# A different order of GpSimd's work in a row-attention kernel: bo behind the shift of x, the reciprocal deviation between og and og_lo, z row by row

## The chip, the cores and the metric

One core of one Trainium2 chip runs the kernel. The metric is the device time of one execution in microseconds (us), the median of a few executions. A profile is one further execution under the hardware profiler.

## What is computed

`x` is a tensor of 1 x 256 x 256 x 256 (rows s, columns i, channels C). It is group-normalised over all positions (32 groups of 8 channels), and then goes through gated self-attention within every column i, over the 256 rows s, with 8 heads of 32:

```python
m  = group_norm(x)                                # 32 groups
mu, var = mean(m, -1), var(m, -1)                 # per token
z  = (m - mu) * rsqrt(var + 1e-5) * ln_w + ln_b
q, k, v = z @ wq.T, z @ wk.T, z @ wv.T            # 8 heads of 32
gate = sigmoid(z @ wg.T + bg)
logits = q k^T / sqrt(32), masked                 # per column, head: 256 x 256
o  = softmax(logits) v * gate
out = x + (o @ wo.T + bo)
```

## The kernel before, in words

The program is written engine by engine, with semaphores between them; every engine works through a fixed order that is written out by hand. A first part folds the layer-norm weights into the matrices and reads x once for the group statistics. Then comes a loop over 128 pairs of columns. The body of pair p works on the attention of columns 2p ("even") and 2p+1 ("odd") and prepares later pairs meanwhile: x is scaled for pair p+3, z is made, transposed and multiplied into q and k for pair p+2, v and the gate are made for pair p+1, and the output of pair p-1 is finished.

TensorE, in the body of pair p: for each of four units of the even column it takes the natural scores of the odd column (`run_sm`, L838, of which only the row maxima are used), the transposed scores of the even column (`run_st`, L851) and one job (v or gate of pair p+1). Then come the transpose of the maxima, output job 0 of pair p-1, the weighted sum (L866), the key sums (L881); then the odd column: transposed scores in four units with the two `zt` jobs (transposes of z, L781, for pair p+2) behind the first, output job 1, q jobs, k job 0, weighted sum, key sums, k job 1. The transposed scores of a unit lie in one set of PSUM banks, so `run_st` of a unit waits until ScalarE's exponential of the unit before has read them (`s_exp`). Row by row the same is true of the natural scores and VectorE's maxima (`neg_max`, L615).

ScalarE, in order, for the odd column: exponentials 0 to 3 (L453) with drains of zt and q between them, the shift rows sent by DMA, the drain of k job 0, `og_hi` of the even column (L469, which needs `og` from GpSimd), the drain of k job 1, and then exponential 0 of the next pair's even column. `og_hi` of the odd column stands in the next pair, ahead of exponential 0 of its odd column.

VectorE takes the maxima, reciprocals, gates and second halves of the drains. At the end of the body of p it takes the row statistics of pair p+3 (L601, behind `shift_x`), and next the maxima of the following pair.

GpSimd has ten kinds of work, all elementwise on SBUF:

- `scale_x`, `shift_x` (L350, L356): x of pair p+3 times the group scale, plus the group shift, into `xn`. There is one `xn`, so `scale_x` waits for the transposes of the pair before (`s_filled["zt"]`), and SyncE loads the next x behind `scale_x` (`s_affine`).
- `make_z` (L364 to L373): reciprocal deviation by a power (L364, L366), then z = (xn - mean) * rstd, two instructions over the four rows of 256.
- `add_keys` (L399), two per column: the first needs exponential 1 of the column, the second exponential 3 (`s_exp`).
- `normalise` (L387): og = og_raw * 1/sum, when `rsum_all` has come by DMA; `og_lo` (L391): og minus its rounded half, when ScalarE's `og_hi` is done.
- `add_bo` (L379): bo onto the residual copy of x, when SyncE's load of it has landed. VectorE adds the output onto it a pair later.

SyncE's queue issues in a fixed order too: store of an output, half of the stacked k, rsum of the odd column, the other half, the residual, rsum of the even column, x (behind `scale_x`), the mask row and the stacked q (behind the drain of q job 1, L635).

Of the kernel before, what the change touches and what calls it, by code (L numbers as in the profile page):

```python
# [7 lines left out]
ALU = mybir.AluOpType  # L8
# [3 lines left out]
P = 128  # L12
# [20 lines left out]
def build_msa(nc, x, mask, ln_w, ln_b, wq, wk, wv, wg, bg, wo, bo, out):  # L33
    _, S, I, C = x.shape
    HD = wq.shape[0]
    NQ = S // P
# [9 lines left out]
    LAST = 2 * PAIRS - 1  # L46
# [10 lines left out]
    with ctx:  # L57
        def sb(name, shape, dt=F32):
            return ctx.enter_context(nc.sbuf_tensor(name, shape, dt))

        def sem(name):
            return ctx.enter_context(nc.semaphore(name))

        ident = sb("ident", [P, P])
        mean_mat = sb("mean_mat", [P, P])
        minus_half = sb("minus_half", [P, 4])
        ln_eps = sb("ln_eps", [P, 4])
        ones_col = sb("ones_col", [P, 32])
        wait_carrier = sb("wait_carrier", [P, 1])
# [51 lines left out]
        xn = sb("xn", [P, NQ * 2, C])  # L121
        row_stats = sb("row_stats", [P, NQ * 2, 6])
        row_mv = sb("row_mv", [P, NQ * 2, 2])
        row_rstd = sb("row_rstd", [P, NQ * 2])
# [45 lines left out]
        s_row_rstd = sem("s_row_rstd")  # L170
        s_z = sem("s_z")
# [24 lines left out]
        def over_pairs(eng, body):  # L196

            body(0, 0, 0, True, 9)
            body(1, 0, 1, False, 9)
            with eng.Fori(0, PAIRS // 2 - 3) as u:  # L200
                body(2 * u + 2, u + 1, 0, False, 9)
                body(2 * u + 3, u + 1, 1, False, 9)
            body(PAIRS - 4, PAIRS // 2 - 2, 0, False, 3)
            body(PAIRS - 3, PAIRS // 2 - 2, 1, False, 2)
            body(PAIRS - 2, PAIRS // 2 - 1, 0, False, 1)
            body(PAIRS - 1, PAIRS // 2 - 1, 1, False, 0)
# [112 lines left out]
        @block.gpsimd  # L319
        def _(pool):  # L320
            chain = [0]

            def link(ins):
                chain[0] += 1
                ins.then_inc(s_pool, 1)
                pool.wait_ge(s_pool, chain[0])

            link(nc.gpsimd.memset(ident[:, :], 0.0))
            link(nc.gpsimd.affine_select(out=ident[:, :], in_=ident[:, :], compare_op=ALU.not_equal, fill=1.0,
                                         base=0, pattern=[[-1, P]], channel_multiplier=1))  # L330
            nc.gpsimd.memset(mean_mat[:, :], 1.0 / P).then_inc(s_stored[0], 1)
            nc.gpsimd.memset(ln_eps[:, :], LN_EPS).then_inc(s_stored[1], 1)
            nc.gpsimd.memset(ones_col[:, :], 1.0)
            link(nc.gpsimd.memset(pick[:, :, :], 0.0))
            for j in range(4):
                nc.gpsimd.memset(pick[:, j, :].rearrange("p (r k) -> p r k", k=4)[:, :, j:j + 1], 1.0)
            nc.gpsimd.memset(minus_half[:, :], -0.5).then_inc(s_const, 1)

            pool.wait_ge(s_gn_var, 1)
            link(nc.gpsimd.tensor_scalar(gn_var[:, :], gn_var[:, :], GN_EPS, None, ALU.add))  # L340
            nc.gpsimd.tensor_tensor(gn_rstd[:, :], gn_var[:, :],
                                    minus_half[:, 0:1].to_broadcast([P, GROUPS]), ALU.pow).then_inc(s_gn_rstd, 1)
            pool.wait_ge(s_gn_rows, 1)

            def scale_x(pair):
                pool.wait_ge(s_x, 16 * (pair + 1))
                if not (isinstance(pair, int) and pair == 0):
                    pool.wait_ge(s_filled["zt"], 2 * pair)
                rows = gn_scale_row[:, :].unsqueeze(1).to_broadcast([P, NQ * 2, C])
                nc.gpsimd.tensor_tensor(xn[:, :, :], xt[:, :, :, :].rearrange("p q i c -> p (q i) c"), rows, ALU.mult)\  # L350
                         .then_inc(s_affine, 1)

            def shift_x(pair):
                pool.wait_ge(s_affine, 2 * pair + 1)
                shifts = gn_shift_row[:, :].unsqueeze(1).to_broadcast([P, NQ * 2, C])
                nc.gpsimd.tensor_tensor(xn[:, :, :], xn[:, :, :], shifts, ALU.add).then_inc(s_affine, 1)  # L356

            def affine(pair):
                scale_x(pair)
                shift_x(pair)  # L360

            def make_z(pair):
                pool.wait_ge(s_row_stats, pair + 1)
                nc.gpsimd.tensor_tensor(row_rstd[:, :], row_mv[:, :, 1], ln_eps[:, :], ALU.add).then_inc(s_row_rstd, 1)  # L364
                pool.wait_ge(s_row_rstd, 2 * pair + 1)
                nc.gpsimd.tensor_tensor(row_rstd[:, :], row_rstd[:, :], minus_half[:, :], ALU.pow)\  # L366
                         .then_inc(s_row_rstd, 1)
                pool.wait_ge(s_row_rstd, 2 * pair + 2)
                rows = [P, NQ * 2, C]
                nc.gpsimd.tensor_tensor(xn[:, :, :], xn[:, :, :], row_mv[:, :, 0:1].to_broadcast(rows), ALU.subtract)\  # L370
                         .then_inc(s_z, 1)
                pool.wait_ge(s_z, 2 * pair + 1)
                nc.gpsimd.tensor_tensor(xn[:, :, :], xn[:, :, :], row_rstd[:, :].unsqueeze(2).to_broadcast(rows), ALU.mult)\  # L373
                         .then_inc(s_z, 1)

            def add_bo(pair, half, par):
                pool.wait_ge(s_xres[par], 16 * (half + 1))
                rows = xb[:, par].rearrange("p q i c -> p (q i) c")
                nc.gpsimd.tensor_tensor(rows, rows, bo_row[:, :].unsqueeze(1).to_broadcast([P, NQ * 2, C]), ALU.add)\  # L379
                         .then_inc(s_xb, 1)  # L380

            def normalise(c, b):
                if not (isinstance(c, int) and c == 0):
                    pool.wait_ge(s_og_lo, c)
                pool.wait_ge(s_rsum_loaded, 16 * (c + 1))
                pool.wait_ge(s_og_raw, c + 1)
                nc.gpsimd.tensor_tensor(og[:, :, :], og_raw[:, :, :], rsum_all[:, b], ALU.mult).then_inc(s_og, 1)  # L387

            def og_lo(c, b):
                pool.wait_ge(s_og_hi, c + 1)  # L390
                nc.gpsimd.tensor_tensor(ogt[b][1][:, :, :], og[:, :, :], ogt[b][0][:, :, :].bitcast(F32), ALU.subtract)\  # L391
                         .then_inc(s_og_lo, 1)

            def add_keys(c, m):

                pool.wait_ge(s_exp, 4 * c + 2 * m + 2)
                if not (isinstance(c, int) and c == 0):
                    pool.wait_ge(s_sums, c)
                nc.gpsimd.tensor_tensor(key_sums[:, m, :, :], probs[:, m, 0, :, :], probs[:, m, 1, :, :], ALU.add)\  # L399
                         .then_inc(s_key_sums, 1)  # L400

            affine(0)
            make_z(0)
            affine(1)
            make_z(1)
            affine(2)

            def body(pair, half, par, first, left):
                if left >= 2:
                    make_z(pair + 2)  # L410
                add_keys(2 * pair, 0)
                add_keys(2 * pair, 1)
                if not first:
                    normalise(2 * pair - 1, 1)
                    og_lo(2 * pair - 1, 1)
                add_bo(pair, half, par)

                add_keys(2 * pair + 1, 0)
                if left >= 3:
                    scale_x(pair + 3)  # L420
                add_keys(2 * pair + 1, 1)
                if left >= 3:
                    shift_x(pair + 3)
                normalise(2 * pair, 0)
                og_lo(2 * pair, 0)

            over_pairs(pool, body)
            normalise(LAST, 1)
            og_lo(LAST, 1)

# [308 lines left out]
        def _(pe):  # L739
            pe.wait_ge(s_const, 1)  # L740
            pe.wait_ge(s_w_folded, 1)
            for n, name in enumerate("qkvgo"):
                for k in range(NC):
                    for m in range(NM):
                        last = nc.tensor.transpose(psum[:, n, k * HD + m * P:k * HD + (m + 1) * P],
                                                   w_nat[name][:, m, k * P:(k + 1) * P], ident[:, :])
                last.then_inc(s_w_transposed, 1)
            for a in range(MT):
                for q in range(NQ):
                    last = nc.tensor.transpose(psum[:, 5, a * S + q * P:a * S + (q + 1) * P],  # L750
                                               mask_bias[:, q, a * P:(a + 1) * P], ident[:, :])
            last.then_inc(s_w_transposed, 1)
            for m in range(NM):
                last = nc.tensor.matmul(psum[:, 6, m * P:(m + 1) * P], bias["v"][:, m:m + 1].to_broadcast([P, P]),
                                        ident[:, :], start=True, stop=True)
# [12 lines left out]
            def run_job(kind, number, pair, dp, par):  # L768

                at = pair + dp  # L770
# [4 lines left out]
                held[bank] = (kind, number, dp)  # L775
                ps = job_psum[bank]
                if kind == "zt":
                    pe.wait_ge(s_z, 2 * at + 2)
                    for i in range(2):
                        for q in range(NQ):  # L780
                            last = nc.tensor.transpose(ps[:, i * S + q * P:i * S + (q + 1) * P],  # L781
# [183 lines left out]
```

## Time and profile before

| | |
|---|---|
| median of 3 executions | 4237.41 us (4236.38 to 4243.47) |
| profiled execution, its own time | 4232.33 us |
| span of the profiled core | 4230.5 us |
| TensorE matmul busy | 3866.6 us (91%) |
| TensorE weight load busy | 3226.7 us (76%) |
| VectorE busy | 3157.8 us (75%) |
| ScalarE busy | 1822.5 us (43%) |
| GpSimd busy | 3409.4 us (81%) |

The span is the time from the first to the last instruction of the profiled execution; its own time is what the same execution took as the metric counts it. Busy time is the union of an engine's instructions. TensorE appears as two rows, the weight loads (PEld) and the matmuls (PE), which overlap. A matmul's end is modelled, so its busy time is an upper reading; starts are better marks than ends there.

### The profile page before, as it was taken

To read this page: it belongs to the slowest core of one execution; us is meant where nothing else is said; L and a number is where in the kernel's file an instruction comes from. 1 tells how busy PE (TensorE), PEld (TensorE's weight loads), DVE (VectorE), ACT (ScalarE), POOL (GpSimd) and SP (SyncE) were. 2 spreads that over 40 slices of the span, in tenths; PEclk is the share of its full clock that TensorE was granted. 3 is DMA by queue.
4 is the path that set the end of the run, shared out by engine and by line. 5 is a ranking of instruction groups with operands and counts; after the bars stand their busy time and mean duration, and the time that the engine had idled before them with its cause. 6 is when DMAs were issued, how large, how long until landed. Compare 5 with 4: busy or idle time off the path is not lost.

```text
span 4230.5 us, 105520 instructions
## 1 busy us (share of the span) xinstructions
PE 3866.6 (91%) x36896; PEld 3226.7 (76%) x36896; DVE 3157.8 (75%) x6351; ACT 1822.5 (43%) x2305; POOL 3409.4 (81%) x1937
## 2 busy tenths in 40 slices
PE   0039999999999999999999999999999999999997
PEld 0037888888888888888888888888888888888886
DVE  7947777777777777777777777777777777777775
ACT  0014444444444444444444444444444444444443
POOL 0038888888888888888888888888888888888886
PEclk6569999999999999999999999999999999999999
DMA  7826666666676666666666666666666666676664
GB/s 301 358 63 174 172 185 169 185 169 185 167 187 171 181 178 178 179 173 186 168 184 170 182 172 181 178 175 181 173 186 168 185 170 186 167 184 173 182 177 123
DMA packets 439286, 764.39 MB, mean 181 GB/s; under 512 B 69452, under 2 KB 108492, under 8 KB 437196
## 3 DMA queue, kind: packets, MB, share of 16 engines
q1 hardware_dynamic: 394200, 742.98, 63.6%
q10 hardware_dynamic: 45056, 21.00, 1.8%
q8 instruction: 19, 0.31, 0.0%
q14 instruction: 11, 0.09, 0.0%
HBM read 272.70 MB, written 84.16 MB: 84 GB/s over the span
## 4 chain that ended last, share of the span: by engine, by line
SPq 24%; PE 19%; issue 18%; POOL 17%; DMA 12%; DVE 8%; ACTq 1%; ACT 1%; POOLq 0%; DVEq 0%
SPq L244 13%; SPq L252 7%; DMA rsum_all<-rsum_rows 6%; PE psum L789 6%; POOL key_sums L399 5%; PE psum L851 4%; PE psum L838 4%; DMA qs<-shift 4%; POOL xn L356 3%; POOL xn L350 3%; POOL og L387 3%; POOL og_lo L391 3%; DMA xs<-in_x_dram 2%; PE psum L810 2%; SPq L257 2%
## 5 line engine op out<-in xcount | busy, mean ns | idle before, releaser
L615 DVE TENSOR_REDUCE neg_max<-psum 128x2 f32<-128x512 f32 x2048 | 1301.8, 678 | 58.6 <-PE psum L838 43.0
L453 ACT ACTIVATE probs<-psum 128x1024 f32<-128x1024 f32 x1024 | 1048.9, 1024 | 660.1 <-PE psum L851 658.9
L399 POOL TENSOR_TENSOR key_sums<-probs 128x1024 f32<-128x1024 f32 x512 | 1221.5, 2397 | 13.1 <-ACT probs L453 11.7
L838 PE MATMUL psum<-ks,qs 97*128 97x256 f32 x4096 | 705.4, 290 | 38.8 <-DVE neg_max L615 14.0
L851 PE MATMUL psum<-qs,ks 99*128 99x256 f32 x4096 | 688.4, 290 | 38.5 <-DMA qs<-shift 30.7
L838 PEld LDWEIGHTS psum<-ks,qs 97*128 97x128 f32 x4096 | 599.2, 190 | 122.1 <-DVE neg_max L615 74.4
L851 PEld LDWEIGHTS psum<-qs,ks 99*128 99x128 f32 x4096 | 558.1, 190 | 89.9 <-DMA qs<-shift 59.3
L469 ACT ACTIVATE og_hi<-og 128x512 fp32r<-128x512 f32 x256 | 161.7, 632 | 1054.0 <-POOL og L387 1054.0
L866 PE MATMUL psum<-probs,v 128*32 128x256 f32 x8192 | 496.7, 383 | 1.2 <-issue 1.2
L379 POOL TENSOR_TENSOR xb<-xb,bo_row 128x1024 f32<-128x1024 f32 x128 | 308.0, 2406 | 221.1 <-DMA xb<-in_x_dram 221.1
L391 POOL TENSOR_TENSOR og_lo<-og,og_hi 128x512 fp32r<-128x512 f32 x256 | 328.3, 1282 | 189.9 <-ACT og_hi L469 189.9
L657 DVE RECIPROCAL rsum<-psum 128x128 f32<-128x128 f32 x256 | 243.8, 952 | 246.2 <-PE psum L881 246.2
L601 DVE BATCH_NORM_STATS2 row_stats<-xn 128x6 f32<-128x256 f32 x512 | 179.9, 414 | 308.0 <-POOL xn L356 308.0
L387 POOL TENSOR_TENSOR og<-og_raw,rsum_all 128x512 f32<-128x512 f32 x256 | 329.8, 1288 | 79.6 <-DMA rsum_all<-rsum_rows 74.7
L866 PEld LDWEIGHTS psum<-probs,v 128*32 128x32 f32 x8192 | 240.6, 110 | 197.7 <-issue 49.0
L350 POOL TENSOR_TENSOR xn<-xt,gn_scale_row 128x1024 f32<-128x1024 f32 x128 | 307.6, 2403 | 30.9 <-PE psum L781 29.6
L810 PE MATMUL psum<-w_hi_o,og_hi 128*128 128x256 f32 x1024 | 311.5, 304 | 11.8 <-POOL og_lo L391 7.6
L356 POOL TENSOR_TENSOR xn<-xn,gn_shift_row 128x1024 f32<-128x1024 f32 x128 | 305.9, 2390 | 0.2
L649 DVE SCALAR_TENSOR_TENSOR xb<-psum,keep,xb 128x256 f32<-128x256 f32 x512 | 224.2, 479 | 90.8 <-PE psum L810 85.9
L635 DVE SCALAR_TENSOR_TENSOR stage_k<-psum,bias_k,stage_k 128x512 fp32r<-128x512 f32 x256 | 191.1, 746 | 131.5 <-ACT stage_k L440 131.5
L800 PE MATMUL psum<-w_lo_v,zt_hi 128*128 128x256 f32 x1024 | 289.1, 282 | 0.0
L800 PE MATMUL psum<-w_hi_v,zt_lo 128*128 128x256 f32 x1024 | 288.8, 282 | 0.0
(127 smaller groups left out, 8175.4 us busy)
## 6 DMA issues: line engine op xcount, KB each, us to landing
qs<-stage_q SPq DMA_DIRECT2D x1536, 128.0 KB, 2.4
ks<-stage_k SPq DMA_DIRECT2D x1536, 128.0 KB, 3.0
xs<-in_x_dram SPq DMA_DIRECT2D x16, 4096.0 KB, 12.2
xt<-in_x_dram SPq DMA_DIRECT2D x128, 512.0 KB, 4.1
xb<-in_x_dram SPq DMA_DIRECT2D x128, 512.0 KB, 3.6
rsum_all<-rsum_rows SPq DMA_DIRECT2D x256, 256.0 KB, 3.0
out_dram<-xb SPq DMA_DIRECT2D x128, 512.0 KB, 2.9
rsum_rows<-rsum ACTq DMA_DIRECT2D x256, 64.0 KB, 2.1
```

Source lines behind the costliest of these rows:

```text
L244: sp.dma_start(dst.bitcast(F32), stage["q", part][32 * g:32 * g + 32, :, :].bitcast(F32))\
L350: nc.gpsimd.tensor_tensor(xn[:, :, :], xt[:, :, :, :].rearrange("p q i c -> p (q i) c"), rows, ALU.mult)\
L356: nc.gpsimd.tensor_tensor(xn[:, :, :], xn[:, :, :], shifts, ALU.add).then_inc(s_affine, 1)
L387: nc.gpsimd.tensor_tensor(og[:, :, :], og_raw[:, :, :], rsum_all[:, b], ALU.mult).then_inc(s_og, 1)
L391: nc.gpsimd.tensor_tensor(ogt[b][1][:, :, :], og[:, :, :], ogt[b][0][:, :, :].bitcast(F32), ALU.subtract)\
L399: nc.gpsimd.tensor_tensor(key_sums[:, m, :, :], probs[:, m, 0, :, :], probs[:, m, 1, :, :], ALU.add)\
L453: nc.scalar.activation(probs[:, unit // 2, unit % 2, :, :].rearrange("p g q -> p (g q)"), st_psum.rearrange("p b n -> p (b n)"), ACT.Exp). ...
L615: nc.vector.tensor_reduce(neg_max[:, :, unit + 4 * h], sm_psum[:, h, :].rearrange("p (q k) -> p q k", q=NQ), X, ALU.max, negate=True).then ...
L800: last = nc.tensor.matmul(ps[:, q * HD:(q + 1) * HD], lhs, w[:, c, :], start=(n == 0), stop=(n == 5))
L838: last = nc.tensor.matmul(sm_psum[:, h, q * S:(q + 1) * S], qs[par][0:ROWS_MAX, head, col * S + q * P:col * S + (q + 1) * P], ks[par][0:RO ...
L851: last = nc.tensor.matmul(st_psum[:, g // 2, (g % 2) * S:(g % 2 + 1) * S], ks[par][0:ROWS_ALL, 4 * m + g, col * S + k * P:col * S + (k + 1 ...
L866: last = nc.tensor.matmul(o_psum[32 * g:32 * g + 32, m * S:(m + 1) * S], vt[par][:, col, k, h:h + HEAD_DIM], probs[:, m, k, g, :], start=( ...
```

## The change

The order of GpSimd's work in the body changes, and z is computed in another form.

| old order | new order |
|---|---|
| rstd and z of pair p+2 | og of column 2p-2 |
| keys of 2p, first and second | rstd of pair p+2 |
| og, og_lo of 2p-1 | og_lo of 2p-2 |
| bo of pair p | z of pair p+2, four rows |
| keys of 2p+1, first | keys of 2p, first and second |
| scale x of pair p+3 | og, og_lo of 2p-1 |
| keys of 2p+1, second | scale x of pair p+3 |
| shift x of pair p+3 | keys of 2p+1, first and second |
| og, og_lo of 2p | shift x of pair p+3 |
| | bo of pair p |

Column 2p-2 of the new order is the even column of the pair before, so its og and og_lo have only moved over the border of the body; in the round of the loop they stand where they stood, except that bo is now ahead of them and the two rstd instructions between them. z takes four `tensor_scalar` instructions of 256 elements, each with two scalars per partition (subtract the mean, multiply by rstd), in place of two `tensor_tensor` instructions of 1024 elements with broadcast operands. The wait for rstd stands ahead of og_lo (in the first bodies behind a one-element carrier instruction), and the wait between the two halves of z is gone. `s_z` counts once a pair.

```diff
-            def make_z(pair):
+            def make_rstd(pair):
                 pool.wait_ge(s_row_stats, pair + 1)
                 nc.gpsimd.tensor_tensor(row_rstd[:, :], row_mv[:, :, 1], ln_eps[:, :], ALU.add).then_inc(s_row_rstd, 1)
                 pool.wait_ge(s_row_rstd, 2 * pair + 1)
                 nc.gpsimd.tensor_tensor(row_rstd[:, :], row_rstd[:, :], minus_half[:, :], ALU.pow)\
                          .then_inc(s_row_rstd, 1)
+
+            def make_z(pair):
+                for r in range(NQ * 2):
+                    last = nc.gpsimd.tensor_scalar(xn[:, r, :], xn[:, r, :], row_mv[:, r, 0:1], row_rstd[:, r:r + 1],
+                                                   ALU.subtract, ALU.mult)
+                last.then_inc(s_z, 1)
+
+            def carry_rstd(pair):
                 pool.wait_ge(s_row_rstd, 2 * pair + 2)
-                rows = [P, NQ * 2, C]
-                nc.gpsimd.tensor_tensor(xn[:, :, :], xn[:, :, :], row_mv[:, :, 0:1].to_broadcast(rows), ALU.subtract)\
-                         .then_inc(s_z, 1)
-                pool.wait_ge(s_z, 2 * pair + 1)
-                nc.gpsimd.tensor_tensor(xn[:, :, :], xn[:, :, :], row_rstd[:, :].unsqueeze(2).to_broadcast(rows), ALU.mult)\
-                         .then_inc(s_z, 1)
+                nc.gpsimd.tensor_tensor(pool_carrier[:, :], minus_half[:, 0:1], minus_half[:, 0:1], ALU.mult)
...
             def body(pair, half, par, first, left):
+                if not first:
+                    normalise(2 * pair - 2, 0)
+                if left >= 2:
+                    make_rstd(pair + 2)
+                    if first:
+                        carry_rstd(pair + 2)
+                    else:
+                        pool.wait_ge(s_row_rstd, 2 * (pair + 2) + 2)
+                if not first:
+                    og_lo(2 * pair - 2, 0)
                 if left >= 2:
                     make_z(pair + 2)
                 add_keys(2 * pair, 0)
...
                 if not first:
                     normalise(2 * pair - 1, 1)
                     og_lo(2 * pair - 1, 1)
-                add_bo(pair, half, par)
-
-                add_keys(2 * pair + 1, 0)
                 if left >= 3:
                     scale_x(pair + 3)
+                add_keys(2 * pair + 1, 0)
                 add_keys(2 * pair + 1, 1)
                 if left >= 3:
                     shift_x(pair + 3)
-                normalise(2 * pair, 0)
-                og_lo(2 * pair, 0)
+                add_bo(pair, half, par)
 
             over_pairs(pool, body)
+            normalise(LAST - 1, 0)
+            og_lo(LAST - 1, 0)
             normalise(LAST, 1)
             og_lo(LAST, 1)
...
                 if kind == "zt":
-                    pe.wait_ge(s_z, 2 * at + 2)
+                    pe.wait_ge(s_z, at + 1)
```

## Rows read from the trace of the kernel before

**Rows 1.** The page: the chain that ended last, its shares by engine.

```profile
SPq 24%; PE 19%; issue 18%; POOL 17%; DMA 12%; DVE 8%; ACTq 1%; ACT 1%; POOLq 0%; DVEq 0%
```

**Rows 2.** Busy time by engine, steady stretch (columns: PE, PEld, DVE, ACT, POOL).

```profile
325.00:4148.00 3823.00, 3751.93 (x35985) 3133.41 (x35984) 2880.78 (x5623) 1777.32 (x2250) 3321.32 (x1875) 1.00 0.66 177
```

**Rows 3.** Timeline of TensorE's weight loads: start us, us, operation, [idle before <-releaser].

```profile
324.98 0.90 PEld L781 LDWEIGHTS psum<-ident,xn 128*128 128x128 f32 x8
...
2007.10 0.90 PEld L781 LDWEIGHTS psum<-ident,xn 128*128 128x128 f32 x8
...
2025.60 0.55 PEld L851 LDWEIGHTS psum<-qs,ks 99*128 99x128 f32 x4
...
2037.93 0.90 PEld L781 LDWEIGHTS psum<-ident,xn 128*128 128x128 f32 x8
...
4148.71 0.90 PEld L781 LDWEIGHTS psum<-ident,xn 128*128 128x128 f32 x8
```

**Rows 4.** Timeline of ScalarE, the pair from 2007.10.

```profile
2014.32 1.03 ACT L453 ACTIVATE probs<-psum 128x1024 f32<-128x1024 f32 x1 [0.27 <-PE psum L851]
...
2023.23 0.63 ACT L469 ACTIVATE og_hi<-og 128x512 fp32r<-128x512 f32 x1 [4.68 <-POOL og L387]
2023.77 0.67 ACT L440 ACTIVATE stage_k<-psum,bias_k 128x512 fp32r<-128x512 f32 x1
2024.33 1.01 ACT L453 ACTIVATE probs<-psum 128x1024 f32<-128x1024 f32 x1
```

**Rows 5.** Timeline of GpSimd, the same pair.

```profile
2006.93 1.28 POOL L391 TENSOR_TENSOR og_lo<-og,og_hi 128x512 fp32r<-128x512 f32 x1 [0.74 <-ACT og_hi L469]
2010.12 2.41 POOL L379 TENSOR_TENSOR xb<-xb,bo_row 128x1024 f32<-128x1024 f32 x1 [1.92 <-DMA xb<-in_x_dram]
...
2014.85 2.40 POOL L350 TENSOR_TENSOR xn<-xt,gn_scale_row 128x1024 f32<-128x1024 f32 x1
2017.21 2.38 POOL L399 TENSOR_TENSOR key_sums<-probs 128x1024 f32<-128x1024 f32 x1
2019.55 2.40 POOL L356 TENSOR_TENSOR xn<-xn,gn_shift_row 128x1024 f32<-128x1024 f32 x1
2021.88 1.31 POOL L387 TENSOR_TENSOR og<-og_raw,rsum_all 128x512 f32<-128x512 f32 x1
2023.94 1.27 POOL L391 TENSOR_TENSOR og_lo<-og,og_hi 128x512 fp32r<-128x512 f32 x1 [0.74 <-ACT og_hi L469]
...
2026.55 1.90 POOL L370 TENSOR_TENSOR xn<-xn,row_mv 128x1024 f32<-128x1024 f32 x1
...
2030.38 4.75 POOL L399 TENSOR_TENSOR key_sums<-probs 128x1024 f32<-128x1024 f32 x2
```

**Rows 6.** Timelines of the body from 2282.52: weight loads, GpSimd, ScalarE.

```profile
2282.52 0.90 PEld L781 LDWEIGHTS psum<-ident,xn 128*128 128x128 f32 x8
...
2298.07 1.33 POOL L387 TENSOR_TENSOR og<-og_raw,rsum_all 128x512 f32<-128x512 f32 x1
...
2300.54 1.02 ACT L453 ACTIVATE probs<-psum 128x1024 f32<-128x1024 f32 x1
...
2301.60 0.53 PEld L851 LDWEIGHTS psum<-qs,ks 99*128 99x128 f32 x4
...
2314.46 0.90 PEld L781 LDWEIGHTS psum<-ident,xn 128*128 128x128 f32 x8
```

**Rows 7.** Timeline of GpSimd, start of the kernel.

```profile
236.59 0.30 POOL L340 TENSOR_SCALAR gn_var<-gn_var 128x32 f32<-128x32 f32 x1 [234.32 <-DVE gn_var L587]
```

**Rows 8.** Who waited for whom, 1000 to 4000 us: total us, times, longest.

```profile
PEld psum L838 <- DVE neg_max L615: 53.2, 159, 0.7
...
PEld psum L881 <- POOL key_sums L399: 14.0, 37, 1.0
```

**Rows 9.** Timelines of VectorE and of SyncE's queue, the pair from 2007.10.

```profile
2016.81 0.73 DVE L635 SCALAR_TENSOR_TENSOR stage_q<-psum,bias_q,stage_q 128x512 fp32r<-128x512 f32 x1
...
2018.24 0.76 SPq L257 DMA_DIRECT2D ks<-mask_rows  x1
```

## What I expect, written before the change was run

> **What bounds the kernel now.** I read first the page's shares by engine along the chain that ended last. The longest share is SyncE's queue (SPq, 24%), with TensorE 19%, GpSimd 17% and 18% "issue" [rows 1]: no single engine owns the chain, so shares alone decide nothing. Next, the busy time between the first and the last column block of the steady stretch: TensorE's matmuls are busy 3751.93 of 3823.00 us at a granted clock of 1.00, which is 98% [rows 2]; GpSimd 3321.32, 87%. TensorE paces the kernel, and what others can take or give is the little time in which it is held.
>
> The repeating unit is one body of the pair loop. I measure it from one block of zt transposes (L781) to the next. The first starts at 324.98, the last at 4148.71, and 125 bodies lie between them: 3823.73 / 125 = 30.59 us a body; the two adjacent ones of the pair I read in detail are 2007.10 and 2037.93, 30.83 apart [rows 3]. All times below are of this pair; "+x" counts from its transposes at 2007.10. Columns are c = 2p (even) and 2p+1 (odd).
>
> The timeline of ScalarE shows a loop which the shares hide [rows 4]. The fourth exponential of the odd column starts at 2014.32 and ends at 2015.35 (+8.25). ScalarE then comes to og_hi of the even column (L469), finds no og, and sits until 2023.23. Queued behind it on ScalarE are the second k drain (2023.77) and the first exponential of the next pair (2024.33, ending 2025.34). The second score block of that next pair (L851, I call it st1) writes the PSUM which that exponential reads, and it starts at 2025.60, 0.26 later [rows 3, 4]. In another body the gap is 0.04: exponential 2300.54 + 1.02 = 2301.56, st1 at 2301.60 [rows 6]. So TensorE already runs next to this loop: og(2p) on GpSimd, og_hi, k drain, exponential, st1. What sets og(2p), at 2021.88, is GpSimd's order [rows 5].
>
> **The change, part by part.** *bo behind the shift.* In the old order GpSimd does og_lo(2p-1) until 2008.21, waits for the residual until 2010.12 and adds bo for 2.41, then first keys, scale (2014.85), second keys (2017.21), shift (2019.55), og(2p) (2021.88) [rows 5]. By the time it reaches the second keys, their exponential (2015.35) is 1.86 old. GpSimd was late there, so work ahead of that point counted.
>
> In the new order og_lo(2p-1) is followed at once by scale. scale needs the transposes, which start at 2007.10 and take 0.90 to load all eight, so they are done about 2008.2 [rows 3]: both conditions fall together. scale costs 2.36 from start to start (2014.85 to 2017.21), the first keys about the same: GpSimd is ready for the second keys at 2008.2 + 2.36 + 2.36 = 2012.9, and their exponential ends at 2015.35. It waits 2.5 us there. Everything saved ahead of that point (the wait of 1.91 for the residual, the 2.37 of bo, cheaper z) flows into this wait and ends nothing earlier.
>
> Behind that point the new order is keys, shift, bo, og(2p), and nothing hides bo any more. Worked out: 2015.35, plus about 0.08 from a ScalarE end to a GpSimd start (2023.23 + 0.63 = 2023.86 to 2023.94) [rows 4, 5] = 2015.43; keys 2.34 (2017.21 to 2019.55) = 2017.77; shift 2.33 (2019.55 to 2021.88) = 2020.10; bo 2.41 less the 0.04 by which neighbours overlap = 2.37: og(2p) at 2022.47, against 2021.88 now. From there rows 4 give 2024.33 - 2021.88 = 2.45 to the exponential and 1.01 for it: it ends at 2025.93, and with 0.05 st1 is at 2025.98, +18.88.
>
> From st1 to the next transposes TensorE needs 2037.93 - 2025.60 = 12.33 here, and 2314.46 - 2301.60 = 12.86 in the other body [rows 3, 6]; the exponential of the odd column came at +8.25 and is tied to the transposes by TensorE's own work. The new body is then 18.88 + 12.33 = 31.21 by the one and 31.74 by the other. I take 31.33: nearer the ordinary body than the one that a late shift row stretched. That is 0.74 over 30.59, times 125 = 93 us. The other body shows the loop at work already: its og(2p) is at 2298.07, +15.55, close to the +15.37 forecast here, st1 at +19.08, and it is 31.94 long [rows 6].
>
> *The wait of 0.74 in og_lo(2p).* The reciprocal deviation now fills it. Its two instructions and their waits take 2026.55 - (2023.94 + 1.27) = 1.34 [rows 5]; of it 0.74 disappear. They sit behind og(2p), outside the loop above. The price is that og_lo(2p) ends 0.6 later after its og; its reader, output job 0, comes on TensorE behind all four score blocks, and TensorE passed st1, the second of them, only at 2025.60, when og_lo had just ended (2025.21): several us of cover, so nothing.
>
> *z row by row.* Now two instructions over 1024 elements, 2026.55 to 2030.38, 3.83 [rows 5]. The trace has no row with two pointer scalars. Below: a TENSOR_SCALAR of 32 elements takes 0.30 [rows 7]; with the other 224 elements at 0.6 ns, guessed for a single input, 0.43 a row, 1.7 for four. Above: 224 elements at 1.7 ns (the 1.90 of L370 less about 0.16, over 1024) are 0.38, with 0.30 0.68 a row; doubled, if both operations ran as passes, 1.06 and 4.3. I take 2.4, since one fused pass replaces two. z needs to be done before the next even column's keys are late. In the old order the second of them starts at 2030.38 + 2.37 = 2032.75 and TensorE bears it [rows 5]. In the new one GpSimd reaches z at 2022.47 + 1.24 + 1.34 + 1.24 = 2026.3, ends it at 2028.7 and could start the second keys at 2031.1; with z at 4.1 us it would be where it is today. So z is worth 0 in the steady body, and 1.4 us once at the start, where TensorE waits for the first z.
>
> The Trainium skill (GPSIMD Engine Reference, "When to use GPSIMD") calls one-input work roughly line-rate, which at 1.2 GHz would make a row about 0.3 + 0.19 and z 2.0; the same page ("Performance pitfalls for Q7 kernels") charges about 102 cycles for each small read command, and eight scalar reads would make that 2.7 as an estimate. Either leaves the sum as it stands; no row here shows it.
>
> *SyncE.* load_x waits for scale, which now ends some 6 us earlier. But the next issues, mask and stacked q, wait for the second q drain, done at 2016.81 + 0.73 = 2017.54, and the mask goes out at 2018.24 [rows 9]. The queue gains 0.7 at most, not 6, and only stacked k, the residual and rsum follow, none of which the loop waits for. The residual lands by 2010.1 and is wanted at 2020.1: hidden.
>
> *VectorE.* The shift ends 1.8 earlier (2017.77 + 2.40 = 2020.17 for 2021.95), so the row statistics and the maxima behind them come earlier. TensorE waited 53.2 us for these maxima in 3000 us, and 14.0 for key sums [rows 8]: 67.2 / 98 bodies = 0.69 a body. All of it lies ahead of st1, which now waits for ScalarE; the gain is swallowed.
>
> **The sum.** 4232.33 (the profiled execution) + 93 - 1.4 = 4324. The median of the runs shown is 5.1 above it: 4329.
>
> **The rivals.** *Faster (0.12).* If og(2p) is not held by the odd column's exponential, because that one comes earlier than I think, then the 0.69 of TensorE's waits goes: 125 x 0.69 = 86, about 4150. It decides where og(2p) starts before about 2021.6 in this body (that is +14.5). For it speaks that GpSimd loses 4.8 us of work and waits a body; against it, that 2015.35 + 0.08 + 2.34 + 2.33 + 2.37 is past 2021.6 and holds no freedom. The Trainium skill (Perfetto Trace Analysis, "Optimization Strategies" for DMA) says to optimise those engines that block the path while TensorE sits idle; read as a rule that lighter work on a blocking engine pays, it gives this rival's time.
>
> *No change (0.07).* st1 comes as late as it does today, 0.74 before my forecast, because the chain from the exponential through keys, shift, bo and og is that much shorter than the rows say. Its five terms would have to be off by a tenth together; they scatter by hundredths. 4230 to 4245.
>
> *The z rows are slow (0.05, slower).* GpSimd's own round becomes the bound. Its round without z is at most 30.83 less z's 3.83 and the waits of 1.91 and 0.74: 24.35. From 7.0 us for z (1.75 a row) it exceeds my 31.33; at 1.9 a row, the whole of a present instruction of 1024 elements, the body is 31.95: 4232 + 125 x 1.36 = 4402. The rows put a row of z at 1.06 at most.
>
> **Chances.** Forecast 0.76, slow z 0.05, faster 0.12, no change 0.07. The forecast's own range is from 31.05 (st1 at +18.83 with the shortest rest I would take, 12.2) to 31.5 a body: 4290 to 4350. To hold 8 in 10 the range reaches down to no change, 4240, and up to 4352. A difference of 0.2% (8 us) is what a measurement of this kernel can tell. Slower 0.81, same 0.07, faster 0.12.
>
> **What would show it.** og(2p) at +15.4 in every body with no scatter; GpSimd idle about 2.5 in front of the odd column's second keys, released by ScalarE; TensorE's wait ahead of st1 released by ScalarE's exponential, over 1 us a body, and hardly any for the maxima; bodies of 31.2 to 31.5; z rows of 0.43 to 0.7. I am wrong if og(2p) comes before +14.5, or if st1 has another releaser.

## The result, and the profile after

The changed kernel takes 4341.24 us (median of 4 executions, 4334.96 to 4343.80) against 4236.90 for the kernel before: a ratio of 1.0241, 95% interval 1.0224 to 1.0259. It is slower by about 104 us. Its profiled execution spans 4338.0 us, the one before 4230.5.

The weight loads of TensorE in the changed kernel, in time order (start us, us, operation, [idle before <-releaser]; "..." marks rows left out); L798 are the zt transposes (L781 before), L868 the transposed scores (L851 before). The first and the last block of transposes, and one body between them:

```profile
326.87 0.90 PEld L798 LDWEIGHTS psum<-ident,xn 128*128 128x128 f32 x8
...
2022.92 0.90 PEld L798 LDWEIGHTS psum<-ident,xn 128*128 128x128 f32 x8
...
2041.87 0.54 PEld L868 LDWEIGHTS psum<-qs,ks 99*128 99x128 f32 x4 [1.62 <-ACT probs L470]
...
2054.00 0.90 PEld L798 LDWEIGHTS psum<-ident,xn 128*128 128x128 f32 x8
...
4252.79 0.90 PEld L798 LDWEIGHTS psum<-ident,xn 128*128 128x128 f32 x8
```

125 bodies take 4252.79 - 326.87 = 3925.92 us, 31.41 each, against 30.59 [rows 3]. That is 102 of the 107.5 us between the spans; 1.9 more stand ahead of the first block (326.87 for 324.98), and 3.4 at the end. In the body shown, st1 starts at 2041.87 - 2022.92 = +18.95, after a wait of 1.62 us for ScalarE's exponential. In [rows 3] it started at +18.50 and the row named no wait for ScalarE.

The body of [rows 3] is a late one, so the averages say more. Over the bodies that begin between 1000 and 4000 us, st1 starts at +18.09 before (from +17.16 to +19.32) and at +18.91 after (from +18.84 to +18.95). From st1 to the next transposes it is 12.50 in both kernels. The whole 0.82 of a body is lost ahead of st1.

ScalarE in the same body. The odd column's last exponential, then og_hi of the even column with its idle time, the k drain and exponential 0 of the next pair:

```profile
2030.22 1.03 ACT L470 ACTIVATE probs<-psum 128x1024 f32<-128x1024 f32 x1 [0.27 <-PE psum L868]
...
2039.70 0.63 ACT L486 ACTIVATE og_hi<-og 128x512 fp32r<-128x512 f32 x1 [5.29 <-POOL og L392]
2040.24 0.67 ACT L457 ACTIVATE stage_k<-psum,bias_k 128x512 fp32r<-128x512 f32 x1
2040.81 1.01 ACT L470 ACTIVATE probs<-psum 128x1024 f32<-128x1024 f32 x1
```

GpSimd in the same body:

```profile
2024.14 2.41 POOL L351 TENSOR_TENSOR xn<-xt,gn_scale_row 128x1024 f32<-128x1024 f32 x1 [0.94 <-PE psum L798]
2026.49 2.40 POOL L404 TENSOR_TENSOR key_sums<-probs 128x1024 f32<-128x1024 f32 x1
2031.32 2.39 POOL L404 TENSOR_TENSOR key_sums<-probs 128x1024 f32<-128x1024 f32 x1 [2.43 <-ACT probs L470]
2033.67 2.38 POOL L357 TENSOR_TENSOR xn<-xn,gn_shift_row 128x1024 f32<-128x1024 f32 x1
2036.01 2.41 POOL L384 TENSOR_TENSOR xb<-xb,bo_row 128x1024 f32<-128x1024 f32 x1
2038.38 1.28 POOL L392 TENSOR_TENSOR og<-og_raw,rsum_all 128x512 f32<-128x512 f32 x1
...
2042.27 4.86 POOL L373 TENSOR_SCALAR xn<-xn,row_mv,row_rstd 128x256 f32<-128x256 f32 x4
2047.09 4.75 POOL L404 TENSOR_TENSOR key_sums<-probs 128x1024 f32<-128x1024 f32 x2
```

The exponential ends at 2031.25, the second keys start at 2031.32 after 2.43 us of idle, and og follows at 2038.38: +15.46. bo now stands in that stretch, where [rows 5] have it ahead of the first keys. The idle time of GpSimd has moved: 1.92 us for the residual before, 2.43 us for an exponential after. scale waited 0.94 us for the transposes, which the longer wait behind it covers. z takes 4.82 us from start to start, where [rows 5] have 3.83.

Who waited for whom in the changed kernel, 1000 to 4000 us (total us, times, longest):

```profile
POOL key_sums L404 <- ACT probs L470: 226.5, 95, 2.4
PEld psum L868 <- ACT probs L470: 155.8, 96, 1.6
```

Both waits come once a body (95 and 96 times, about 95.5 bodies in that stretch), with 2.38 and 1.62 us a time. The waits of TensorE for the maxima and for the key sums, 53.2 and 14.0 us in [rows 8], are gone from this view. Those 67 us lay at about +13 (key sums) and between +17 and +18.5 (maxima), ahead of st1, and have been taken up in its new wait.

### The profile page after: what moved, and what is told of

Same layout as the page of the kernel before. It is cut to its first block, busy times and chain, and to the rows that moved or that the text cites. A ratio compares the mean times of both kernels' runs of the same rounds, so it can differ in the third digit from the quotient of the medians.

```text
span 4338.0 us, 106026 instructions
## 1 busy us (share of the span) xinstructions
PE 3821.9 (88%) x36896; PEld 3219.5 (74%) x36896; DVE 3192.7 (74%) x6351; ACT 1825.6 (42%) x2305; POOL 3544.6 (82%) x2196
## 4 chain that ended last, share of the span: by engine, by line
POOL 48%; issue 35%; PE 4%; DMA 4%; SPq 3%; DVE 3%; POOLq 1%; ACT 0%; ACTq 0%; DVEq 0%
POOL key_sums L404 17%; POOL xn L373 10%; POOL og L392 7%; POOL xn L357 7%; POOL xb L384 6%; DMA xs<-in_x_dram 2%; SPq L245 2%; PE psum L806 2%; DVE gn_stats L587 1%; POOL row_rstd L367 1%; SPq L253 1%; DMA rsum_all<-rsum_rows 1%; PE psum L868 1%; PE psum L855 1%; DMA qs<-shift 1%
## 5 line engine op out<-in xcount | busy, mean ns | idle before, releaser
L470 ACT ACTIVATE probs<-psum 128x1024 f32<-128x1024 f32 x1024 | 1048.6, 1024 | 644.4 <-PE psum L868 644.3
L868 PE MATMUL psum<-qs,ks 99*128 99x256 f32 x4096 | 695.2, 292 | 224.5 <-ACT probs L470 184.5
L868 PEld LDWEIGHTS psum<-qs,ks 99*128 99x128 f32 x4096 | 558.0, 190 | 294.9 <-ACT probs L470 211.3
L855 PE MATMUL psum<-ks,qs 97*128 97x256 f32 x4096 | 658.6, 283 | 13.1 <-DMA ks<-stage_k 9.6
L855 PEld LDWEIGHTS psum<-ks,qs 97*128 97x128 f32 x4096 | 589.8, 190 | 52.0 <-DMA ks<-stage_k 7.7
L373 POOL TENSOR_SCALAR xn<-xn,row_mv,row_rstd 128x256 f32<-128x256 f32 x512 | 620.6, 1226 | 0.0
L674 DVE RECIPROCAL rsum<-psum 128x128 f32<-128x128 f32 x256 | 243.7, 952 | 246.9 <-PE psum L898 246.9
```

The lines of the kernel that those rows point to most:

```text
L373: last = nc.gpsimd.tensor_scalar(xn[:, r, :], xn[:, r, :], row_mv[:, r, 0:1], row_rstd[:, r:r + 1], ALU.subtract, ALU.mult)
L470: nc.scalar.activation(probs[:, unit // 2, unit % 2, :, :].rearrange("p g q -> p (g q)"), st_psum.rearrange("p b n -> p (b n)"), ACT.Exp). ...
L855: last = nc.tensor.matmul(sm_psum[:, h, q * S:(q + 1) * S], qs[par][0:ROWS_MAX, head, col * S + q * P:col * S + (q + 1) * P], ks[par][0:RO ...
L868: last = nc.tensor.matmul(st_psum[:, g // 2, (g % 2) * S:(g % 2 + 1) * S], ks[par][0:ROWS_ALL, 4 * m + g, col * S + k * P:col * S + (k + 1 ...
```

## The experiments

The first four ran together, the next four together, and the last two together, each beside fresh runs of the kernel before, whose medians were 4235.17, 4228.73 and 4235.06 us. Experiments of different groups are therefore compared by their ratios, or by their bodies. Between experiments of one group the times will do. +x counts from a body's first zt transpose, and "body" is the distance of the first and last block of transposes over 125.

**z in its old form.** The changed kernel, with the four rows replaced by the two instructions of before (a line of "..." marks code left out, here and below):

```diff
-                for r in range(NQ * 2):
-                    last = nc.gpsimd.tensor_scalar(xn[:, r, :], xn[:, r, :], row_mv[:, r, 0:1], row_rstd[:, r:r + 1],
-                                                   ALU.subtract, ALU.mult)
-                last.then_inc(s_z, 1)
+                rows = [P, NQ * 2, C]
+                nc.gpsimd.tensor_tensor(xn[:, :, :], xn[:, :, :], row_mv[:, :, 0:1].to_broadcast(rows), ALU.subtract)\
+                         .then_inc(s_z, 1)
+                pool.wait_ge(s_z, 2 * pair + 1)
+                nc.gpsimd.tensor_tensor(xn[:, :, :], xn[:, :, :], row_rstd[:, :].unsqueeze(2).to_broadcast(rows), ALU.mult)\
+                         .then_inc(s_z, 1)
...
-                    pe.wait_ge(s_z, at + 1)
+                    pe.wait_ge(s_z, 2 * at + 2)
```

> The changed kernel with z as it was: two instructions over 1024 elements (3.83 us) in place of four rows (4.83 us). Theory (bo stands behind the odd column's last exponential and delays og, and with it og_hi and the next exponential on ScalarE): z lies in GpSimd's spare time, so the body stays at 31.4 us and the time within 10 us of 4341. Rival (the slow rows of z are the loss, 1.0 us a body times 125 = 125 us): back to about 4220 to 4240.

Measured: 4338.07 us, ratio to before 1.0245 (1.0228 to 1.0262), body 31.36. The slower z is worth nothing here that can be measured, although 1.0 us a body would be 125 us and so just about the size of the loss. The rival of z falls.

**bo between the keys.** The changed kernel, GpSimd's order alone:

```diff
                 add_keys(2 * pair + 1, 0)
+                add_bo(pair, half, par)
                 add_keys(2 * pair + 1, 1)
                 if left >= 3:
                     shift_x(pair + 3)
-                add_bo(pair, half, par)
```

> The changed kernel with bo moved from behind the shift to between the two key sums of the odd column, where GpSimd idles 2.4 us. Theory: og(2p) comes at +13.0 instead of +15.4, exponential 0 of the next pair ends at +16.5, the second score block is then held by TensorE's own work only, at about +17.5, the body is about 30.0 and the time 4341 - 125 x 1.4 = 4165. Rival of z: GpSimd's work is the same, so 4341 stays. Rival of the early x load (its DMA traffic delays the shift row): 4341 stays, the load is as early as in the changed kernel.

Measured: 4170.34 us, ratio 0.9839 (0.9823 to 0.9855), body 30.06. One instruction of 2.4 us moved back over two others takes 171 us off the changed kernel, and the result is 1.6% faster than the kernel before. Rows of GpSimd, of ScalarE and of TensorE's weight loads in one body, whose transposes start at 2009.71:

```profile
2015.79 2.41 POOL L384 TENSOR_TENSOR xb<-xb,bo_row 128x1024 f32<-128x1024 f32 x1
2018.15 2.39 POOL L404 TENSOR_TENSOR key_sums<-probs 128x1024 f32<-128x1024 f32 x1
2020.51 2.37 POOL L357 TENSOR_TENSOR xn<-xn,gn_shift_row 128x1024 f32<-128x1024 f32 x1
2022.85 1.28 POOL L392 TENSOR_TENSOR og<-og_raw,rsum_all 128x512 f32<-128x512 f32 x1
```

```profile
2024.16 0.63 ACT L486 ACTIVATE og_hi<-og 128x512 fp32r<-128x512 f32 x1 [2.93 <-POOL og L392]
2024.69 0.67 ACT L457 ACTIVATE stage_k<-psum,bias_k 128x512 fp32r<-128x512 f32 x1
2025.48 1.03 ACT L470 ACTIVATE probs<-psum 128x1024 f32<-128x1024 f32 x1
```

```profile
2026.98 0.55 PEld L868 LDWEIGHTS psum<-qs,ks 99*128 99x128 f32 x4
```

bo now lies in the hole of 2.43 us and the second keys start without a wait. og is at +13.14, the exponential ends at 2026.51, and st1 starts at 2026.98, +17.27, with 0.47 us to spare.

**bo alone moved in the kernel before.**

```diff
-                add_bo(pair, half, par)
-
                 add_keys(2 * pair + 1, 0)
                 if left >= 3:
                     scale_x(pair + 3)
                 add_keys(2 * pair + 1, 1)
                 if left >= 3:
                     shift_x(pair + 3)
+                add_bo(pair, half, par)
                 normalise(2 * pair, 0)
```

> The kernel before with one edit only: bo moved behind the shift of x, ahead of og(2p). z and the reciprocal deviation are as before. Theory: the second key sum of the odd column waits for its exponential and og(2p) is at +15.4, the body 31.4, the time 4335 to 4345. Rival of z: 4237 or less. Rival of the order of rstd: 4237.

Measured: 4315.48 us, ratio 1.0188 (1.0171 to 1.0205), body 31.23, 20 us under the lower end of what was expected. This one edit makes about 80 us of the 104. Its waits show the same two pieces, once a body for TensorE:

```profile
POOL key_sums L399 <- ACT probs L452: 280.3, 192, 2.7
...
PEld psum L850 <- ACT probs L452: 157.3, 97, 1.6
```

**og_hi later on ScalarE.** The changed kernel with GpSimd untouched:

```diff
                 c = 2 * pair
                 exps(c, 0)
+                if not first:
+                    og_hi(c - 2, 0)
                 exps(c, 1)
...
                 if left >= 2:
                     drain_hi("k", 0, pair + 2, par)
-                og_hi(c - 1, 0)
                 if left >= 2:
                     drain_hi("k", 1, pair + 2, par)
...
             over_pairs(act, body)
+            og_hi(LAST - 1, 0)
             store_rsum(LAST, 1)
```

> The changed kernel with GpSimd untouched; only ScalarE's og_hi of the even column is moved behind the drain of k job 1 and behind exponential 0 of the next pair. og(2p) stays at +15.4, but nothing is queued behind it that TensorE needs. Theory: the second score block at about +17.5, body about 30.0, time about 4165. If the delay of og worked through GpSimd's own round or through another reader than ScalarE's queue, the time stays at 4341.

Measured: 4252.34 us, ratio 1.0042 (1.0027 to 1.0056), body 30.71. On average st1 starts at +17.51, as expected, although og, at +15.70, is even a little later than in the changed kernel. But the time came down by 89 us and not by 176. The waits say what took over (L900 are the key sums on TensorE):

```profile
PEld psum L900 <- POOL key_sums L404: 108.5, 97, 1.2
```

GpSimd after the odd column's last exponential still has keys, shift, bo, og, rstd, og_lo, z and two keys to do before TensorE's key sums. That is a second loop, and the slow z lies in it.

**The same, with z in its old form.** Both edits, og_hi later and z as before.

> ScalarE's og_hi of the even column behind exponential 0 of the next pair, as in the run before, and z in its old form (3.83 us for 4.83). In the run before the body was 30.72, and TensorE waited for GpSimd's key sums: with the first loop opened, the second one was GpSimd's round from the odd column's last exponential over keys, shift, bo, og, rstd, og_lo, z and both keys of the next pair to TensorE's key sums. Theory: 1.0 us off z shortens that loop, until TensorE's own 30.0 binds: 4160 to 4175. If z is worthless there too, 4252 stays.

Measured: 4152.14 us, ratio 0.9818 (0.9802 to 0.9835), body 29.92. The wait for key sums is gone from the view. 1.0 us off z takes 0.80 off the body here, 100 us, and 95 by the ratios; in the first experiment it was worth nothing measurable. This is the fastest of all the kernels run. og is at +15.6 in it, as late as in the slow kernel: a late og does no harm when nothing that TensorE needs is queued behind it.

**Half of bo.** The changed kernel, with bo added to half of the rows; the other half of the output lacks it:

```diff
-                rows = xb[:, par].rearrange("p q i c -> p (q i) c")
-                nc.gpsimd.tensor_tensor(rows, rows, bo_row[:, :].unsqueeze(1).to_broadcast([P, NQ * 2, C]), ALU.add)\
+                rows = xb[:, par, 0, :, :]
+                nc.gpsimd.tensor_tensor(rows, rows, bo_row[:, :].unsqueeze(1).to_broadcast([P, 2, C]), ALU.add)\
```

> The changed kernel with bo added only to the first half of the rows of s (one instruction over 512 elements, 1.24 us in place of 2.37; the other half of the output lacks bo). Theory: og(2p) at +14.3 instead of +15.4, exponential 0 ends at +17.8, the second score block starts at +17.8, the body is 30.3 to 30.5, the time 4341 - 125 x 1.05 = 4210, give or take 15: what is taken off bo comes off the body one for one. Rival (bo's place disturbs through memory traffic or through z): 4320 to 4341.

Measured: 4224.11 us, ratio 0.9985 (0.9975 to 0.9994), body 30.51. The instruction takes 1.29 us for 2.41, so 1.12 came off it. On average st1 starts at +17.81 for +18.91, so 1.10 of the 1.12 arrives there, and 31.41 - 30.51 = 0.90 comes off the body. The stretch behind st1 grew by 0.20, from 12.50 to 12.70: TensorE's wait for the DMA of the shift row is longer here.

```profile
PEld psum L868 <- DMA qs<-shift: 74.4, 98, 1.5
```

In the changed kernel the same row of the same view reads:

```profile
PEld psum L868 <- DMA qs<-shift: 54.1, 95, 1.3
```

**bo and scale in the kernel before.** The edit of bo alone left about 25 us of the loss open. Beside that edit, scale was moved ahead of the first keys:

```diff
+                if left >= 3:
+                    scale_x(pair + 3)
                 add_keys(2 * pair + 1, 0)
-                if left >= 3:
-                    scale_x(pair + 3)
                 add_keys(2 * pair + 1, 1)
```

> The kernel before with bo moved behind the shift and scale moved ahead of the first key sum of the odd column, so that SyncE's load of x goes out 3.5 us earlier, as in the changed kernel; z and the place of rstd are as before. It asks for the 25 us by which the edit of bo alone (4315) stayed below the whole change (4341). If the earlier x load is what makes the shift row land later, 4335 to 4345; if the rest lies with rstd between og and og_lo or with z, 4315.

Measured: 4314.32 us, ratio 1.0202 (1.0185 to 1.0219), body 31.20. Next to bo alone (1.0188, body 31.23) the earlier x load makes no difference that can be told. From the first experiment (ratio 1.0245, body 31.36, z in its old form) this kernel differs only in the place of rstd with its wait, the border of the body and the carrier instruction of the first bodies. Some 20 us (18 by the ratios, 21 by the bodies) go with these.

Where they are lost can be read. st1 starts at +18.91 on average in the changed kernel, with z in its old form and with bo alone, and at +18.90 here. The stretch behind st1 is 12.50 and 12.46 in the first two and 12.32 and 12.30 in the last two. There TensorE waits for the shift row, in 3000 us 54.1 us in the changed kernel, and with z in its old form, with bo alone, and with bo and scale:

```profile
PEld psum L870 <- DMA qs<-shift: 51.4, 96, 1.2
```

```profile
PEld psum L850 <- DMA qs<-shift: 31.9, 73, 0.9
```

```profile
PEld psum L850 <- DMA qs<-shift: 31.4, 78, 1.0
```

ScalarE issues that row 8.4 us behind st1 on average in all four, so the row takes longer to land after the same issue. Why is not shown, and rstd was not moved alone. bo's move in the kernel before thus cost 0.82 ahead of st1 and gave 0.18 back behind it; the changed kernel has the loss without that gain.

**bo between the keys, z in its old form.**

> The changed order with bo between the two key sums of the odd column, and z in its old form. Theory: at 30.05 a body GpSimd has spare time, so 1.0 us off z is worth little: 4160 to 4172, as with the rows of z (4170). If GpSimd's round still binds in part, down to 4130.

Measured: 4161.96 us, ratio 0.9840 (0.9824 to 0.9857), next to 0.9839 with the rows. z is hidden here as well.

**All three edits.** bo between the keys, z in its old form, og_hi later.

> The changed order with all three: bo between the two key sums of the odd column, z in its old form, and ScalarE's og_hi of the even column behind exponential 0 of the next pair. Each of bo's place and og_hi's place alone reached the state in which the second score block waits for TensorE's own work (bodies of 30.05 and 29.91). Theory: the loop over ScalarE is already open with either, so both together give what the better one gives, 4145 to 4160. If they add up: 4080.

Measured: 4167.89 us, ratio 0.9843 (0.9829 to 0.9856). The gains do not add up, as expected of two ways out of one loop. The kernel that has og_hi and z alone had 0.9818: that would be about 11 us less, which was not expected, but the two intervals overlap a little. The bodies are 30.01 and 29.92. Both hold TensorE at the shift row: 68.5 us in 3000 here, 46.3 there. Whether the difference is real, and why the row lands later in the one, stays open.

**og_hi later in the kernel before.**

> The kernel before, with GpSimd untouched, and only ScalarE's og_hi of the even column moved behind exponential 0 of the next pair. Theory of the loop: in the kernel before it is only just closed (score block 0.04 to 0.3 behind the exponential), and VectorE's late maxima and SyncE's late queue hold TensorE at the same place, so the gain is small: 4200 to 4235. If ScalarE's queue alone held the kernel before, 4160.

Measured: 4234.66 us, ratio 0.9998 (0.9989 to 1.0008): nothing. st1 stays at +18.03 for +18.09. TensorE is held at the same place by VectorE's maxima. The row has the total of [rows 8], 53.2 us:

```profile
PEld psum L840 <- DVE neg_max L617: 53.2, 160, 0.7
```

In VectorE's order the maxima stand behind the row statistics, and these wait for the shift of x. The same wait in the kernel before and in the changed kernel:

```profile
DVE row_stats L601 <- POOL xn L356: 224.8, 98, 3.4
```

```profile
DVE row_stats L618 <- POOL xn L357: 83.6, 95, 0.9
```

That the late shift is what makes the maxima late is a reading of this order; no run moved the shift alone.

## Why the prediction was right, point by point

- **The loop over ScalarE's queue.** Right. The chain read from [rows 3 to 5] (exponential, keys, shift, bo, og, og_hi, k drain, exponential, st1) is what the changed kernel's rows show, with the releasers named. Moving bo out of it (4170) ends the loss. Moving og_hi out of it ends the wait and most of the loss (4252), and all of it once z is cheaper too (4152). Halving bo brings st1 forward by 1.10 for 1.12 off bo.
- **og(2p) at +15.37, st1 at +18.88.** Measured +15.46 and +18.95 in the body shown, +15.41 and +18.91 on average, with hardly any scatter.
- **What is saved ahead of the second keys is lost in a wait of 2.5.** Measured 2.43 in the body shown, and 2.38 on average in 95 of about 95.5 bodies. Scale's own wait for the transposes, 44.4 us in 3000, had been put at nothing; it lies ahead of this wait and costs nothing.
- **A body of 31.33, 93 us in the loop.** Measured 31.41 and 102. The term behind st1, taken between the two rows 12.33 and 12.86 as about 12.45, is 12.13 in the body shown (2054.00 - 2041.87) and 12.50 on average. Forecast 4329, measured 4341.
- **z at 2.4 us.** Wrong, and outside the bound given (1.7 to 4.3). A row of z takes 1.2 us, four 4.82. The step that failed is "since one fused pass replaces two": per element, the fused form with two pointer scalars costs 4.82 / 1024 = 4.7 ns, more than both old instructions together (3.83 / 1024 = 3.7). The bounds started from a TENSOR_SCALAR of 32 elements [rows 7] that adds one constant, which is no such instruction, and the 0.6 ns an element of the lower bound was a guess that no run shows. I had also said that 4.1 us would leave the second keys where they are. At 4.82 the second of the next even column's keys starts 0.9 later than in z's old form (+26.5 for +25.6), and still nothing waits for it: 4341 and 4338. So the conclusion, z worth 0, held although the price did not.
- **1.4 us gained at the start.** Wrong with it. From the first scale of x on GpSimd to the first transpose the changed kernel takes 256.2 - 243.0 = 13.2 us, the one before 255.7 - 243.7 = 12.0: 1.2 lost, of which 1.0 is z and 0.2 the carrier instruction ahead of it.
- **The rival of slow z** asked for 7.0 us before GpSimd's own round binds. At 4.8 GpSimd's work did not bind here. With ScalarE's loop opened, the part of the round that ends at the key sums did (4252 against 4152), so the margin was smaller than the round alone said: TensorE's key sums need the keys before the round is full.
- **SyncE.** The mask row goes out at about +10.7 in the changed kernel, at +11.1 in [rows 9]. The x load, some 6 us earlier, delayed nothing that the loop waits for, and the experiment with scale moved as well (1.0202 against 1.0188) shows no effect that can be told.
- **VectorE.** Its earlier maxima were swallowed by the wait for ScalarE, and come out as a gain as soon as that wait goes: the runs suggest that they are part of why 4152 and 4170 beat the kernel before, which og_hi's move alone did not (4235).
- **The faster rival** (4150) was the state that the kernel reaches once bo is out of the loop: its condition, og(2p) before about +14.5, is met at +13.14 in the experiment that took 4170. That lighter work on a blocking engine pays was not put to the test by the change, which made z 1.0 us dearer and saved only waits. Half of bo, lighter work inside the loop, did pay; z in its old form, lighter work outside it, did not. What decided was which work stood between two named points.

## What to carry to other kernels

Before an operation is moved in an engine's order, find the last point at which that engine must wait for others anyway, and the next result that others wait for. Work ahead of the wait is free up to the length of the wait. Work behind it delays the result in full, and the kernel pays for that as long as the result is on the loop that binds, whatever the engine's busy share says. A late result can also be met at its reader: see what stands behind the waiting instruction in the reader's queue, and move that ahead. Here the producer's order alone did more (0.9839) than the reader's alone (1.0042). When one loop is opened, price the next one: z went from nothing measurable to about 100 us by an edit on another engine.

## What the hardware showed beyond that

A GpSimd TENSOR_SCALAR with two per-partition scalars from SBUF, over 256 float32 elements of 128 partitions, takes 1.226 us on the mean of 512, by this group of the changed kernel's page (line, engine, operation, count | busy us, mean ns | idle before):

```profile
L373 POOL TENSOR_SCALAR xn<-xn,row_mv,row_rstd 128x256 f32<-128x256 f32 x512 | 620.6, 1226 | 0.0
```

From start to start four of them take 4.82, 1.2 each. A TENSOR_TENSOR with a broadcast operand over all 1024 elements takes 1.90 [rows 5], and the old z had two of them.

The Trainium skill (GPSIMD Engine Reference, "When to use GPSIMD") calls one-input work roughly line-rate, from which I had estimated 2.0 us for the four rows. With the cost per small read command of the same page of the Trainium skill (GPSIMD Engine Reference, "Performance pitfalls for Q7 kernels") the estimate was 2.7. The trace agrees with neither: 4.82.
